# A two-layer decoder on one core: order of ScalarE's decays, two C products and three norms

## The diff under test

ScalarE computes the decays up to step 7 before the square of attention 0's norm (they stood behind it), those up to 9 behind the square, 10 and 11 before and among the eight transpose copies. GpSimd takes the C products of steps 27 and 28 too. TensorE's sums of steps 6 and 7 move ahead of the first score units. The norms 1 (behind attention 0), 2 (behind the gate) and 5 (ahead of the experts) are applied by ScalarE as X * rstd + (-mean * rstd); GpSimd computes the offset with two more small operations.

```diff
-POOL_STEPS = range(4, 27)
+POOL_STEPS = range(4, 29)
+        ACT_LNS = (1, 2, 5)
@@ GpSimd, ln_rstd
                     ch.link(gp.tensor_scalar(lnve[:, z], lnmv[:, z, 1], 1e-5, None, ALU.add))
-                    gp.tensor_tensor(lnrs[:, z], lnve[:, z], mhalf[:, z], ALU.pow).then_inc(s["ln_rstd"], 1)
+                    if L in ACT_LNS:
+                        ch.step(gp.tensor_scalar(lnneg[:, z], lnmv[:, z, 0], -1.0, None, ALU.mult))
+                        ch.link(gp.tensor_tensor(lnrs[:, z], lnve[:, z], mhalf[:, z], ALU.pow))
+                        gp.tensor_tensor(lnoff[:, z], lnneg[:, z], lnrs[:, z], ALU.mult).then_inc(s["ln_rstd"], 1)
+                    else:
+                        gp.tensor_tensor(lnrs[:, z], lnve[:, z], mhalf[:, z], ALU.pow).then_inc(s["ln_rstd"], 1)
@@ ScalarE
             d_u(1)
+            steps_to(7)
             act.wait_ge(s["rope0_rot"], 1)
             sc.activation(SQ0, Q0.rearrange("p t n -> p (t n)"), ACT.Square).then_inc(s["rope0_sq"], 1)
-            steps_to(7)
+            steps_to(9)
             act.wait_ge(s["rope0_done"], 1)
...
+            steps_to(10)
             for i in range(8):
+                if i == 5:
+                    steps_to(11)
                 act.wait_ge(s["tr0_mm"], i + 1)
...
+            def ln_apply(L, hf):
+                act.wait_ge(s["ln_rstd"], 2 * L + hf + 1)
+                for t in range(4 * hf, 4 * hf + 4):
+                    sc.activation(H[:, t, :], X[:, t, :], ACT.Identity, bias=lnoff[:, t:t + 1],
+                                  scale=lnrs[:, t:t + 1]).then_inc(s["ln_h"], 1)
             def gate_tanh(l):
                 for hf in range(2):
+                    if 3 * l + 1 in ACT_LNS:
+                        ln_apply(3 * l + 1, hf)
+                    if l == 0:
+                        act.wait_ge(s["o0_mm"], 2)
...
             for k in (2, 3):
                 for d in range(DT):
                     conv_tanh(k, d)
+                    if k == 3 and d == 0:
+                        ln_apply(2, 0)
+                if k == 3:
+                    ln_apply(2, 1)
                 for d in range(DT):
                     u_half(k, d)
             ln_tr_copy(1)
...
-            ln_tr_copy(3)
+            for hf in range(2):
+                ln_apply(5, hf)
+                ln_tr_copy(3, (hf,))
@@ VectorE: ln_apply(1, hf), ln_apply(2, hf) and ln_apply(5, hf) are gone
@@ TensorE
-            step = iter(range(6, LAYER_STEPS))
+            step = iter(range(8, LAYER_STEPS))
+            acc(6)
             s0(0)
+            acc(7)
             for u in range(UNITS0):
...
                 pv0(u)
-                acc_to(AT0_AT[u] - 2)
+                acc_to(AT0_AT[u] - (3 if u < 2 else 2))
```

More of the change, by code:

```diff
@@ L166, in build @@
         lnrs = sb("lnrs", [P, NT])
+        lnneg = sb("lnneg", [P, NT])
+        lnoff = sb("lnoff", [P, NT])
+        ACT_LNS = (1, 2, 5)
         mhalf = sb("mhalf", [P, NT])
@@ L1214, in _ @@
             ssm_step(LAYER_STEPS - 2)
-            for hf in both:
-                ln_apply(1, hf)
             ssm_step(LAYER_STEPS - 1)
@@ L1243, in _ @@
             gate(0)
-            for hf in both:
-                ln_apply(2, hf)
             for hf in both:
@@ L1399, in _ @@
             gate(1)
-            for hf in both:
-                ln_apply(5, hf)
             for hf in both:
```

## The program it belongs to

```python
def _layernorm(x, axis=-1, eps=1e-05):
    m = jnp.mean(x, axis=axis, keepdims=True)
    v = jnp.var(x, axis=axis, keepdims=True)
    return (x - m) / jnp.sqrt(v + eps)

# SSM, state size 16, 256 channels, 4 x 256 positions
def step(state, inp):
    d, b, c, u = inp
    dA = jnp.exp(d[..., None] * A)
    state = state * dA + (d * u)[..., None] * b[:, None, :]
    y = jnp.einsum('bdn,bn->bd', state, c)
    return (state, y)

x = x + _L0_attn_ref(_layernorm(x, axis=-1), ...)
x = x + _L0_xattn_ref(ctx_1024, _layernorm(x, axis=-1), ...)   # SSM of ctx, gate silu(norm)
x = x + _L0_ffn_ref(_layernorm(x, axis=-1), ...)
```

## Where the time went without the edit

| | value |
|---|---|
| median of three runs | 897.97 us |
| profiled execution | 897.47 us, span 895.7 us |
| busy: PE, DVE, ACT, POOL | 748.8, 687.4, 490.8, 353.7 us |
| chain that ended last | PE 53%, DVE 19%, issue 12%, ACT 11%, POOL 2% |
| 58 to 98 us (rotation and norm of attention 0's heads) | DVE busy 34.74 of 40.00 us, ACT 11.79, granted clock 0.60 |
| 111.3 to 134 us (first attention units) | DVE 20.26 of 22.70 us, PE 16.50, granted clock 0.58 |
| 134 to 193 us (the other units) | DVE 53.65 of 59.00 us, PE 52.76, granted clock 0.97 |
| 209 to 245 us (norm 1, gate, norm 2) | DVE 32.92 of 36.00 us, ACT 9.50 |

### Its profile

How to read it: one execution, slowest core, us unless ns; L and a number is a source line. 1 busy time by engine, 2 the same in 40 slices (tenths; PEclk the granted TensorE clock), 3 DMA queues, 4 the chain that set the end, 5 groups by cost and what they waited for, 6 DMA issues and landing times.

```text
span 895.7 us, 12576 instructions
## 1 busy us (share of the span) xinstructions
PE 748.8 (84%) x4016; PEld 576.6 (64%) x4016; DVE 687.4 (77%) x1230; ACT 490.8 (55%) x1062; POOL 353.7 (39%) x247
## 2 busy tenths in 40 slices
PE   6770479877799986799999999999846899999997
PEld 2240356554433565677877887887734689999996
DVE  4897689889879887898899899899967454444443
ACT  1744458650336603577777877779834254444442
POOL 1001355552331553232333333333534286666663
PEclk9785659998899997899999999999978899999999
DMA  4341123345020212011211111212400344433331
GB/s 174 123 162 35 71 94 128 109 142 222 0 77 0 60 59 94 13 36 36 60 36 36 60 37 37 59 36 60 143 1 0 101 162 141 139 138 139 139 128 48
DMA packets 28886, 74.66 MB, mean 83 GB/s; under 512 B 3632, under 2 KB 6336, under 8 KB 28448
## 3 DMA queue, kind: packets, MB, share of 16 engines
q1 hardware_dynamic: 28384, 71.51, 23.7%
q10 hardware_dynamic: 448, 2.49, 0.8%
HBM read 72.55 MB, written 1.44 MB: 83 GB/s over the span
## 4 chain that ended last, share of the span: by engine, by line
PE 53%; DVE 19%; issue 12%; ACT 11%; POOL 2%; DMA 1%; POOLq 0%; DVEq 0%; ACTq 0%; SPq 0%
PE ps L1862 6%; PE ps L1863 6%; PE ps L1864 6%; PE ps L1827 4%; PE ps L1706 4%; DVE hS L1032 4%; PE ps L1815 3%; PE ps L1748 2%; PE ps L1749 2%; PE ps L1750 2%; PE ps L1797 2%; PE ps L1796 2%; PE ps L1510 2%; DVE H L1089 2%; PE ps L1786 1%
## 5 line engine op out<-in xcount | busy, mean ns | idle before, releaser
L420 POOL TENSOR_TENSOR hS<-hS,BCb 128x512 f32<-128x512 f32 x64 | 82.3, 1290 | 137.7 <-issue 68.2
L1462 DVE SCALAR_TENSOR_TENSOR arena<-ps,arena 128x1024 f32<-128x1024 f32 x32 | 39.2, 1224 | 102.9 <-ACT arena L898 93.1
L443 POOL TENSOR_TENSOR hS<-hS,BCb 128x1024 f32<-128x1024 f32 x23 | 56.2, 2441 | 107.9 <-DVE ps L1024 93.8
L508 POOL TENSOR_TENSOR MHl<-arena,MHh 128x1024 fp32r<-128x1024 f32 x34 | 81.7, 2404 | 17.6 <-ACT MHh L901 17.6
L1491 PE MATMUL ps<-ident,hS 128*128 128x128 f32 x256 | 41.2, 317 | 53.1 <-POOL hS L443 46.6
L1862 PE MATMUL ps<-Wh,MHh 128*128 128x256 f32 x272 | 77.8, 286 | 6.2 <-POOL MHl L508 6.2
L1062 DVE TENSOR_TENSOR_SCAN hS<-dA,ps 128x512 f32<-128x512 f32 x64 | 78.1, 1220 | 2.2
L1863 PE MATMUL ps<-Wl,MHh 128*128 128x256 f32 x272 | 77.5, 285 | 0.0
L1864 PE MATMUL ps<-Wh,MHl 128*128 128x256 f32 x272 | 77.5, 285 | 0.0
L1491 PEld LDWEIGHTS ps<-ident,hS 128*128 128x128 f32 x256 | 34.0, 163 | 63.8 <-POOL hS L443 53.0
L505 POOL TENSOR_TENSOR Wl<-WB,Wh 128x512 fp32r<-128x512 f32 x34 | 47.2, 1391 | 64.2 <-ACT Wh L882 64.2
(11 more groups left out here) (241 smaller groups left out, 2127.6 us busy)
## 6 DMA issues: line engine op xcount, KB each, us to landing
BCb<-bc_dram SPq DMA_DIRECT2D x32, 512.0 KB, 3.8
BCb<-bcq_dram SPq DMA_DIRECT2D x64, 256.0 KB, 3.2
arena<-gate_dram SPq DMA_DIRECT2D x32, 512.0 KB, 3.6
WB<-in_we SPq DMA_DIRECT2D x34, 256.0 KB, 2.7
WB<-in_wqkv SPq DMA_DIRECT2D x1, 3072.0 KB, 13.0
WA<-in_wo ACTq DMA_DIRECT2D x1, 2048.0 KB, 7.6
WA<-in_ffn SPq DMA_DIRECT2D x1, 1408.0 KB, 7.4
pkb<-in_pk SPq DMA_DIRECT2D x2, 698.0 KB, 4.7
```

The lines of the kernel that those rows point to most:

```text
L420: gp.tensor_tensor(h, h, qbc(q)[:, 1:2, :].broadcast_to([P, DT, S]), ALU.mult).then_inc(s["c_ready"], 1)
L443: gp.tensor_tensor(h, h, BCb[g % SB_LOADS][:, 1:2, :].broadcast_to([P, DT, HALF]), ALU.mult).then_inc(s["c_ready"], 1)
L508: gp.tensor_tensor(MHl[:, p, :], MH[p], MHh[:, p, :].bitcast(F32), ALU.subtract).then_inc(s["m_lo"], 1)
```

## On the chip

The kernel now needs 1.5% less time.

The changed kernel takes 884.44 us, the median of four runs (882.92 to 886.2), against 897.69 us (896.33 to 901.73, four runs): a ratio of 0.9846, 95% interval 0.9809 to 0.9882. The profiled execution took 886.2 us, with a span of 884.0 us.

A forecast was written before the change was run, and what follows sets the result against it. VectorE was taken to set the pace in layer 0's scan stage, 75 to 225 us. Gains of 4.4 + 6.5 + 0.3 + 2.7 + 0.5 = 14.4 us, less a little for delayed transposes, gave 884 us, in 878 to 891.

The forecast's parts named there:

- Both of VectorE's waits for the decays go, 10.9 us: Layer 0's scan: with decays moved ahead, VectorE's waits of 4.40 us before 80.11 and 6.52 before 111.33 go.
- All 10.9 us belong to the decays: Layer 0's scan: the forecast credited the 10.9 us to moving ScalarE's decays ahead of the square and transpose copies.
- Nothing for the short waits where attention begins: Start of attention in layer 0: no gain counted for VectorE's short waits, since TensorE's sums come due earlier there too.
- Two more products on GpSimd bring 0.3 us: End of layer 0's scan: moving two 1.23 us C products off VectorE gains 0.3 us; transposes end about 2.2 late.
- Norm 1, hidden on ScalarE, brings 2.7 us: Norm 1, behind attention 0: leaves VectorE between two steps and is hidden on ScalarE, 2.67 us gained.
- 0.5 us for norm 2: Norm 2, behind the gate: stays serial; ScalarE starts the first half earlier, GpSimd's operations delay the second; 0.5 us gained.
- Nothing for the last norm: Last norm, ahead of the experts: stays serial on ScalarE, with no gain or loss counted.
- The feared way to the slow side: Layer 0's 16 attention steps: TensorE's clock stays low, about 38 us more, 922 us; slower by over 1%: chance 0.03.

## Review

### Why the prediction was right, and where its steps missed

The main cause: ScalarE's decays come before VectorE wants them, and TensorE's sums of steps 6 and 7 come before the attention units instead of behind the first, with those of steps 10 and 11 held back a unit. With these two edits alone, the one to ScalarE's order and the one to TensorE's, the kernel took 883.63 us against 898.98; with all the rest of the change and without them, 899.08. The forecast was 884 us in 878 to 891, measured 884.44. Its largest term held, but its term by term account is less good than its sum.

- *Both of VectorE's waits for the decays go, 10.9 us.* Right: 4.40 and 6.52 us of waiting vanish, and the scan of step 8 starts 10.7 us earlier. ScalarE had been idle 15.66 us ahead of its square while the decays behind it had all their inputs. The Trainium skill, "PSUM — Partial Sum Buffer", section "Engine vs sequencer instructions", has ScalarE's, VectorE's and GpSimd's queues as strict FIFO and TensorE's matmuls in program order; the trace agrees, the decays ran only once they stood ahead of the square in the program.
- *All 10.9 us belong to the decays.* The forecast counted TensorE's new order only at the short waits and missed that it is the decays' partner. With the decays early and TensorE's order old, the kernel took 893.46 us: VectorE's product of step 10 then waited 5.21 us for the sum of step 6, which stood behind the first unit's scores and its product with V. With TensorE's new order alone it took 897.63 (899.14 before it).
- *Nothing for the short waits where attention begins, since TensorE's sums come due earlier too.* This step failed. Waits of 0.97 and 1.65 us were in the trace before; both are gone, so scan 27 starts 13.4 us earlier, not 10.7. They also go with TensorE's new order alone, the first of them at the low clock, and stay (0.97 and 1.49) with the decays alone. The forecast saw that sums come earlier, which is so for those of steps 6 and 7, but those of steps 10 and 11 come a unit later: the first unit's transposes no longer stand behind the sum of step 10 (125.09, transposes at 128.89) but behind that of step 9 (121.17 and 124.97 with TensorE's new order alone). That the waits went only because the clock stays high (1.00 against 0.58 in that stretch) is thereby ruled out.
- *Two more products on GpSimd bring 0.3 us.* The mechanism was right, the size off and with it the sign. VectorE is rid of 2 x 1.23 us but now waits 3.16 us for TensorE's transposes, not 2.2, as they took 1.92 us at a granted clock of 0.50 where the forecast had the 1.04 of the high level. From scan 27 to scan 30 the changed kernel takes 25.08 us, 0.7 more than before (24.37), and the kernel with the products and norms but the old decays and sums 25.61: the two products cost rather than pay.
- *Norm 1, hidden on ScalarE, brings 2.7 us.* Right: scan 30 starts 12.7 us earlier than before and the gate behind it 15.2, and 2.6 of the difference lie between scans 30 and 31.
- *0.5 us for norm 2.* From the gate's second addition to the first tanh of the feed-forward it was 13.82 us before and 13.11 in the changed kernel, but 14.26 and 14.39 in two others with the same norm on ScalarE, and in all three 0.3 us more pass between the gate's two additions (4.38 to 4.39 against 4.08): no gain that holds.
- *Nothing for the last norm.* This step failed: 2.2 us are lost. ScalarE needs 2.07 us for four tiles and VectorE 1.38. The second half starts 0.7 us later (664.77 against 664.06 with this norm on VectorE), behind ScalarE's own copy of the first half and GpSimd's two more operations, which end at 664.55; its transposes' copy comes 1.24 us later. The router's eight matmuls then took 4.66 us at a granted clock of 0.77, where it was 3.71 at 0.97 before and 3.62 at 1.00 with this norm back on VectorE; ahead of them TensorE was idle 1.79 us between its two groups of transposes, which run without a gap in the other two. With this norm back on VectorE these 2.3 us return (13.80 to 11.49 us from the last addition to the routing exponential), though the whole kernel's 883.18 us can't be told from 884.44. The Trainium skill, "ScalarE: Activation LUTs", section "What ACT_TABLE_LOAD costs", gives 186 ns, 93 more for each pointer operand and 0.833 ns an element, less 93 for those that follow at once; from it four tiles with two pointers are an estimated 2.06 us, which agrees with the 2.07 measured.
- *Not in the forecast at all:* 2.6 us lost in six steps of layer 1's scan, where two of VectorE's products took 1.84 and 2.91 us instead of 0.70. The stretch from the last tanh to the residual took 18.08 us in the changed kernel, 16.57 in the one with the last norm put back, and 15.44 to 15.47 in the five others, the one with all of the change but decays and sums among them. So no part of the change alone brings it: only the two kernels that have both the new orders and the moved products and norms 1 and 2 show it, and in different sizes. Whether it comes in every run of the changed kernel is open, since only one has a profile.
- The feared way to the slow side, TensorE at the low clock through the attention steps, did not come: the clock was 1.00 from 111.3 to 134 us and 0.96 from 134 to 180.

That the sum came so near is partly luck. From the forecast's 14.4 us to the 11.7 by which the two profiled spans differ it goes so: 2.6 more at attention's start, 1.0 less at the products, 2.2 less at the last norm, 2.6 less in layer 1's scan, 1.3 more in the expert part and 0.8 less in small ones. The expert part took 210.2 to 212.2 us in the seven profiles without regard to the edits, so its 1.3 us are no merit of the change. The medians differ by 13.25 us; what the other executions have less than the profiled one can't be told.

### What to carry to other kernels

Where an engine sits idle before an instruction with later, ready work behind it, move that work ahead of the wait; then ask at once which wait it uncovers on the same ring of buffers, for the two edits here were worth 5.5 and 1.5 us apart and 15.4 together. Take an operation off the pace-setting engine only where that engine has other work to do meanwhile: norm 1, between two steps, paid 2.6 us, and the last norm, which all wait for, cost 2.2. Before handing a product to a slower engine, see who reads it: here a copy that VectorE itself wanted stood two engines behind it.

### What was not expected of the hardware

The same pair of instructions, VectorE's product of two SBUF tensors into PSUM and GpSimd's subtraction, started together in both kernels and was shared out in opposite ways. Before, timelines of VectorE and of GpSimd:

```profile
310.33 0.70 DVE L1053 TENSOR_TENSOR ps<-DU,BCb 128x512 f32<-128x512 f32 x1
```

```profile
310.33 2.90 POOL L467 TENSOR_TENSOR W1l<-WB,W1h 128x1024 fp32r<-128x1024 f32 x1
```

After, the same two views:

```profile
295.77 2.91 DVE L1081 TENSOR_TENSOR ps<-DU,BCb 128x512 f32<-128x512 f32 x1
```

```profile
295.77 2.35 POOL L475 TENSOR_TENSOR W1l<-WB,W1h 128x1024 fp32r<-128x1024 f32 x1
```

Once GpSimd took 0.55 us longer than the 2.35 it takes when it is first, once VectorE took 2.2 longer than its 0.70. Each time the two together took 2.9 us, close to the 3.05 of one behind the other, so the loser seems to wait out the other's instruction. The Trainium skill, "GPSIMD Engine Reference", section "1. Specifications", has GpSimd's SBUF interfaces shared with VectorE, with contention for VectorE instructions with two SBUF inputs; these rows agree. In six of the seven profiles GpSimd lost at this pair, and only in that of the changed kernel did VectorE. Which of the two wins turned on less than the profile resolves; a small shift far upstream may decide over 2 us here, which no run tests. The same shows at the end of layer 0's scan: beside a VectorE scan with both inputs in SBUF GpSimd's product of 128x1024 took 4.33 to 4.34 us in every profile, and 2.34 to 2.35 in the step before.
